# Other batches for the recurrent cell of a graph network: 2, seven of 4, and 2 tiles, each begun earlier

## The chip, the cores and the metric

The kernel runs on one core of a Trainium2 chip. The time of a run is the device time of that core in microseconds (us). The kernel before takes 762.07 us, the median of 3 runs (760.43 to 762.68). One further execution was profiled.

## What is computed

Two layers over a sparse graph of N = 4096 nodes with 128 features. The first weighs neighbours by distance, adds and normalises. The second, where the change lies, is this:

```python
node_support = node_adj_norm @ h
edge_output = _gru_cell(node_support, h, edge_Wih, edge_Whh, edge_bih, edge_bhh)
edge_support = _gat_head(h, node_adj_norm, edge_adj_norm, gat_W[0], gat_a[0])
for i in range(1, HEADS):                    # HEADS = 3
    edge_support = edge_support + _gat_head(h, node_adj_norm, edge_adj_norm, gat_W[i], gat_a[i])
edge_support = edge_support / HEADS
node_output = _gru_cell(edge_support, h, node_Wih, node_Whh, node_bih, node_bhh)
return de[:, None] * edge_output + dn[:, None] * node_output
```

with, in `_gru_cell`, `r = sigmoid(ir + hr)`, `z = sigmoid(iz + hz)`, `n = tanh(inn + r * hn)` and `(1 - z) * n + z * h`. Both adjacencies are the same matrix here. The result is added to h and each row is normalised. `_gat_head` is a softmax over a node's neighbours followed by a weighted sum.

## The kernel before

The first layer finds the edges of each row and leaves compact lists of them. The second layer, `second_layer` (L1422), goes over 32 tiles of 128 nodes. There is no scheduler: each engine has its own function `step(t)`, called for t = 0, 1, 2, ..., and the engines meet through semaphores. An engine takes its instructions strictly in the order in which they are written.

A tile t passes through these pieces.

- **Gathers** (GpSimd, `gather`, L1563 to L1570): five indirect DMAs a tile fetch the rows of the neighbours from `node_table`. GpSimd runs ahead, with eight buffers. Between gathers it computes `power` (L1572 to L1576), the reciprocal root for a batch's normalisation, placed 14 steps after that batch's `begin` in the count of the gathers.
- **Softmax** (step t): VectorE multiplies the gathered logits into slots (`edge_logits`, L1603, one step ahead), TensorE sums them to rows (`row_logits`, L2011, bank psL), VectorE adds a mask (L1616) and goes on with the softmax (L1621 to L1646). TensorE brings the maxima back to the edges in step t + 1 (`to_edges`, L2034, bank psM) and VectorE makes the coefficients (L1656 to L1678).
- **Weighted sums** (TensorE step t + 3, L2023, bank psS), copied to supT by ScalarE (`keep_sums`, L1915).
- **Recurrent cells** (GRU), on batches of tiles. The lists `batches` (L1441) and `begin` (L1442) say which tiles make batch k and in which step it begins. Each engine asks `stages(t, ...)` (L1446) which batches are at which offset o = t - begin[k], and in which order it is to serve them. Two cells, j = 0 and 1, share their banks.

The offsets are these. TensorE (L2099 to L2114): o = 0 `support` (L2056, bank psN) and the reset gate of cell 0 (psR); 1 the two parts of the new state (psW) and the update gate (psZ) of cell 0; 2 and 3 the same for cell 1; 6 `turn_rows` (L2089), which turns the finished batch back into rows, in psN. ScalarE (L1979 to L1995): 0 `keep_support` (L1926) and the reset gate (L1935); 1 `from_state` (L1942) and the update gate (L1949); 2 reset gate, `from_state` of cell 1 and `new_state` of cell 0 (L1956); 3 update gate; 4 `new_state` of cell 1; 13 `normalise` (L1962). VectorE (L1763 to L1797): 2 `candidate` of cell 0 (L1692, L1697); 3 and 4 that of cell 1, then `blend` of cell 0 (L1704, L1708); 5 `blend` of cell 1 and `collect` (L1715, L1718, L1723); 6 and 7 `pair`: two rows each of the sum with h, the statistics and the variance (L1733, L1738, L1741, L1751); 12 `shifts` (L1758).

`keep_support(k)` waits until cell 1 of batch k - 1 has read nsT for its update gate; `turn_rows(k)` waits for `collect` of batch k; `support(k)` waits until the rows of batch k - 2 have left psN. SyncE loads h for a batch and stores its rows (L1532 to L1557).

Before, the batches begin in steps 7, 11, ... , 39: seven of four tiles, then two of two. The last step is 51.

Of the kernel before, what the change touches and what calls it, by code (L numbers as in the profile page):

```python
# [25 lines left out]
P = 128  # L26
# [17 lines left out]
RECS = REC * CHUNKS + 1  # L44
# [1377 lines left out]
def second_layer(nc, ctx, sb, ps, sem, m, w, table_d, padded_d, out):  # L1422
# [15 lines left out]
    SIDE = WINDOWS // 2  # L1438
    BATCH = 4
    WIDE = BATCH * P  # L1440
    batches = [(4 * k, 4) for k in range(7)] + [(28, 2), (30, 2)]  # L1441
    begin = [4 * k + 7 for k in range(9)]  # L1442
    LAST = begin[-1] + 12
    batch_of = {a + i: k for k, (a, n) in enumerate(batches) for i in range(n)}

    def stages(t, *offsets):  # L1446

        return [(k, o) for o in offsets for k in range(len(batches)) if begin[k] + o == t]
# [27 lines left out]
    oT = place(WIDE)  # L1476
# [6 lines left out]
    psL = ps("psL3", [P, 512], F32, ctx)  # L1483
    psM = ps("psM3", [P, 512], F32, ctx)
    psN = ps("psN3", [P, WIDE], F32, ctx)
# [2 lines left out]
    psW = ps("psW", [P, 2, WIDE], F32, ctx)  # L1488
    psI, psH = psW[:, 0, :], psW[:, 1, :]
    pbias = psN[:, 0:8]  # L1490
    rows_l = [bank[:, 0:SUB * GROUPS * HEADS].rearrange("p (s q k) -> p s q k", q=GROUPS, k=HEADS)
              for bank in (psR, psZ)]

# [93 lines left out]
    def _(dve):  # L1587
# [138 lines left out]
        def rows_of(k, i, part):  # L1726

            a, n = batches[k]
            h = H[:, a + i, :]
            if part == 0:  # L1730
                dve.wait_ge(s_tr, k + 1)
                dve.wait_ge(s_back[k % 2], 16 * (k // 2 + 1))
                last = dve.scalar_tensor_tensor(h, psN[:, i * P:(i + 1) * P], m["rec_all"][:, a + i, RECS - 1:RECS], h,  # L1733
                                                ALU.mult, ALU.add)
                ch.mark(last)
            elif part == 1:
                ch.wait()
                ch.mark(dve.bn_stats(st[:, i, :], h))  # L1738
            else:
                ch.wait()  # L1740
                ch.mark(dve.bn_aggr(mv[:, k % 4, i, :], st[:, i, :]))  # L1741
# [18 lines left out]

        def gru(t):

            for k, o in stages(t, 12, 2, 3, 4, 5, 6, 7):  # L1763
                if o == 12:
                    shifts(k)
                elif o == 2:
                    candidate(k, 0, 0)
                    yield
                    candidate(k, 0, 1)
                    yield  # L1770
                elif o == 3:
                    candidate(k, 1, 0)
                    yield
                elif o == 4:
                    candidate(k, 1, 1)
                    yield
                    blend(k, 0, 0)
                    yield
                    blend(k, 0, 1)
                    yield  # L1780
                elif o == 5:
                    blend(k, 1, 0)
                    yield
                    blend(k, 1, 1)
                    yield
                    collect(k, 0)
                    yield
                    collect(k, 1)
                    yield
                    collect(k, 2)  # L1790
                    yield
                elif o == 6:
                    pair(k, 0)
                    yield
                elif o == 7:
                    pair(k, 2)
                    yield  # L1797
# [96 lines left out]
    def _(act):  # L1894
# [71 lines left out]
        def step(t):  # L1966
            if t < NT:
                act.wait_ge(s_lgt, t + 1)
                act.activation(E[:, t % 2, :, :], L[:, t % 2, :, :], ACT.Exp).then_inc(s_p, 1)  # L1969
            if 3 <= t < NT + 3:  # L1970
                keep_sums(t - 3)
            if 1 <= t <= NT:
                b = (t - 1) % 2
                act.wait_ge(s_le, t)
                act.activation(pe3[:, b, :], le[:, b, :], ACT.Exp).then_inc(s_pe, 1)
                node_sum(t - 1)
            if t < NT - 1:
                distances(t + 1)
            for k, o in stages(t, 13, 0, 1, 2, 3, 4):  # L1979
                if o == 13:  # L1980
                    normalise(k)
                elif o == 0:
                    keep_support(k)
                    reset_gate(k, 0)
                elif o == 1:
                    from_state(k, 0)
                    update_gate(k, 0)
                elif o == 2:
                    reset_gate(k, 1)
                    from_state(k, 1)  # L1990
                    new_state(k, 0)
                elif o == 3:
                    update_gate(k, 1)
                elif o == 4:
                    new_state(k, 1)  # L1995
# [7 lines left out]
    def _(pe):  # L2003
# [44 lines left out]
        def support(k):  # L2048
            n = width(k)
            pe.wait_ge(s_supc, batches[k][0] + batches[k][1])  # L2050
            if k == 0:
                pe.wait_ge(s_b8, 1)
            if k >= 2:
                pe.wait_ge(s_var, k - 1)
            for i in range(HEADS):
                last = pe.matmul(psN[:, 0:n], w["gatW"][:, i, :], supT[:, k % 3, i + 1, 0:n],  # L2056
                                 start=(i == 0), stop=(i == HEADS - 1))
            last.then_inc(s_ns, 1)
# [22 lines left out]

        def turn_rows(k):
            pe.wait_ge(s_o, k + 1)
            if k + 1 < len(batches):
                pe.wait_ge(s_nsc, k + 2)
            else:
                pe.wait_ge(s_var, k)
            for i in range(batches[k][1]):
                last = pe.transpose(psN[:, i * P:(i + 1) * P], oT[:, i * P:(i + 1) * P], m["ident"][:, :])  # L2089
            last.then_inc(s_tr, 1)  # L2090

        def step(t):
            if t < NT:
                row_logits(t)
            if 3 <= t < NT + 3:
                weighted_sums(t - 3)
            if 1 <= t <= NT:
                to_edges(t - 1)
            for k, o in stages(t, 6, 0, 1, 2, 3):  # L2099
                if o == 6:  # L2100
                    turn_rows(k)
                elif o == 0:
                    support(k)
                    reset_gate(k, 0)
                elif o == 1:
                    from_state(k, 0)
                    from_input(k, 0)
                    update_gate(k, 0)
                elif o == 2:
                    reset_gate(k, 1)  # L2110
                    from_state(k, 1)
                else:
                    from_input(k, 1)
                    update_gate(k, 1)  # L2114

        for r in range(ROUNDS):
            for s in range(SUB):
                last = pe.matmul(rows_l[r][:, s, :, :].rearrange("p q k -> p (q k)"), U[:, r, s * P:(s + 1) * P],
                                 comb[:, :, :].rearrange("p q k -> p (q k)"), start=True, stop=True)
            last.then_inc(s_l2, 1)  # L2120
        for n, s in ((0, s_wt1), (2, s_wt2)):
            if n:
                pe.wait_ge(s_wc, 1)
            for i in range(2):
                for g in range(3):
                    last = pe.transpose(psW[:, i, g * P:(g + 1) * P], raw[:, n + i, g, :], m["ident"][:, :])
# [329 lines left out]
```

## Time and profile before

| | |
|---|---|
| runs | 760.43, 762.07, 762.68 us |
| profiled execution | 759.68 us, its span 758.0 us |
| busy in the span | TensorE 543.5, VectorE 636.9, ScalarE 503.0, GpSimd 491.4 us |
| second layer | first gather at 475.69 us, last weighted sums end at 721.24 us |
| end of the last rows' normalisation | 752.2 us |

The span lies 1.68 us inside the time of its run. In the rows, times count from the start of the span. One engine's row gives start and duration; two neighbouring rows can overlap a little, because the next instruction enters while the last one drains. A row's "[1.69 <-DMA ...]" is idle time before it and what ended it.

### The profile page before, as it was taken

How to read it: one execution, taken by the hardware profiler on the slowest of the kernel's cores; microseconds unless marked ns; L12 is line 12 of the kernel's file. 1: busy time of each engine (PE TensorE's matmuls, PEld its weight loads, DVE VectorE, ACT ScalarE, POOL GpSimd, SP SyncE). 2: the span in 40 equal slices, each digit the busy share in tenths (PEclk: the TensorE clock that was granted, in tenths of full speed). 3: DMA queues.
4: the chain of work that ended last, by engine and by line, in shares of the span. 5: the costliest groups of instructions: out<-in, count | busy, mean ns of one | idle time of the engine just before them, and what ended most of it. 6: DMA issues, size and time to landing. Idle time of an engine off the chain costs nothing. (4 is left out here: it accounts for less than half of the span.)

```text
span 758.0 us, 13463 instructions
## 1 busy us (share of the span) xinstructions
PE 543.5 (72%) x3703; PEld 421.4 (56%) x3703; DVE 636.9 (84%) x1712; ACT 503.0 (66%) x1116; POOL 491.4 (65%) x698
## 2 busy tenths in 40 slices
PE   4656675767566675766667593246999999999982
PEld 4655565656456564655557452145666666566661
DVE  2799999999999999999999923356789999999865
ACT  1677888888888878888888711034665666766744
POOL 2047878787878787878787730677777777775010
PEclk9756758686877766767675797558999999999997
DMA  9864757575657475757575411233322223322001
GB/s 299 163 233 151 239 170 239 168 239 168 226 181 241 165 240 167 233 173 236 171 241 166 98 30 7 43 68 64 68 53 62 52 64 74 64 62 50 22 15 42
DMA packets 52518, 103.23 MB, mean 136 GB/s; under 512 B 16083, under 2 KB 43238, under 8 KB 48358
## 3 DMA queue, kind: packets, MB, share of 16 engines
q1 hardware_dynamic: 42214, 81.12, 31.8%
q0 software_dynamic: 10240, 21.32, 13.5%
q8 instruction: 32, 0.52, 0.3%
q14 instruction: 32, 0.26, 0.1%
HBM read 96.05 MB, written 6.36 MB: 135 GB/s over the span
## 5 line engine op out<-in xcount | busy, mean ns | idle before, releaser
L513 POOL DMA_INDIRECT G<-messages,idx x160 | 161.2, 1008 | 86.9 <-DVE idx L653 51.8
L1568 POOL DMA_INDIRECT maskT<-node_table,idx_all x160 | 164.6, 1029 | 74.2 <-issue 47.5
L741 ACT ACTIVATE maskT<-psT 128x1024 bf16 (+1 forms) x128 | 130.6, 1020 | 42.7 <-PE psT L875 42.4
L875 PE MATMUL psT<-identb,sg 128*128 128x128 bf16 x1024 | 98.2, 254 | 84.4 <-ACT sg L734 81.9
L592 DVE FIND_INDEX8 pos<-pay,A 128x8 uint32<-128x1024 f32 x128 | 155.3, 1214 | 0.0
L734 ACT ACTIVATE sg<-A 128x1024 bf16<-128x1024 f32 x128 | 134.8, 1053 | 6.6 <-issue 4.5
L875 PEld LDWEIGHTS psT<-identb,sg 128*128 128x128 bf16 x1024 | 77.2, 116 | 105.8 <-ACT sg L734 95.0
L492 POOL TENSOR_SCALAR S<-iota,rec_all,wt 128x64 f32<-128x64 f32 x180 | 101.6, 574 | 0.0
L2023 PE MATMUL psS<-maskT 128*128 128x256 f32 x384 | 96.5, 404 | 0.2
L2023 PEld LDWEIGHTS psS<-maskT 128*128 128x128 f32 x384 | 74.3, 200 | 13.1 <-issue 1.8
L908 PE MATMUL psY<-G,S 128*64 128x129 f32 x384 | 64.6, 427 | 0.0
L888 PE MATMUL psE<-pay,Q 128*128 128x91 f32 x320 | 57.4, 344 | 8.5 <-DVE pay L672 8.5
L888 PEld LDWEIGHTS psE<-pay,Q 128*128 128x128 f32 x320 | 54.1, 258 | 10.0 <-DVE pay L672 9.9
L904 PE MATMUL psY<-eye,yT 128*128 128x129 f32 x64 | 24.0, 476 | 49.5 <-issue 45.3
L908 PEld LDWEIGHTS psY<-G,S 128*64 128x64 f32 x384 | 51.8, 219 | 7.1 <-issue 7.0
L1905 ACT ACTIVATE maskT<-maskT,rec_all 128x64 f32<-128x64 f32 x192 | 48.8, 332 | 0.1
L1969 ACT ACTIVATE maskT<-maskT 128x48 f32<-128x48 f32 x32 | 7.7, 240 | 59.4 <-DVE maskT L1624 57.9
L1678 DVE TENSOR_TENSOR maskT<-maskT 128x576 f32<-128x576 f32 x64 | 45.5, 751 | 0.1
L2011 PEld LDWEIGHTS psL<-maskT 128*64 128x64 f32 x384 | 20.4, 149 | 43.4 <-DVE maskT L1603 25.2
L904 PEld LDWEIGHTS psY<-eye,yT 128*128 128x128 f32 x64 | 15.7, 304 | 51.4 <-issue 51.1
L1575 POOL TENSOR_TENSOR maskT<-maskT,power 128x4 f32<-128x4 f32 (+1 forms) x9 | 9.1, 1011 | 53.6 <-DVE maskT L1751 53.5
L2011 PE MATMUL psL<-maskT 128*64 128x48 f32 x384 | 24.4, 240 | 24.6 <-DVE maskT L1624 19.4
(214 smaller groups left out, 1236.1 us busy)
## 6 DMA issues: line engine op xcount, KB each, us to landing
A<-in_adj SPq DMA_DIRECT2D x32, 2048.0 KB
G<-messages,idx POOLq DMA_INDIRECT x160
maskT<-node_table,idx_all POOLq DMA_INDIRECT x160, 2.6
messages<-maskT SPq DMA_DIRECT2D x8, 258.0 KB, 6.5
mt<-messages SPq DMA_DIRECT2D x32, 64.5 KB, 9.2
maskT<-in_x SPq DMA_DIRECT2D x8, 256.0 KB, 5.1
node_table<-hrow SPq DMA_DIRECT2D x32, 64.0 KB
A<-node_table SPq DMA_DIRECT2D x7, 256.0 KB, 3.4
```

The lines of the kernel that those rows point to most:

```text
L492: last = pool.tensor_scalar(S[:, b, v, :], m["iota"][:, side * HALF:(side + 1) * HALF], m["rec_all"][:, t, RROW * CHUNKS + c:RROW * CHUNKS ...
L513: pool.indirect_dma_start(G[:, b, c, :], None, msg_d[:, :], bass.IndirectOffsetOnAxis(ap=idx[:, b, c:c + 1], axis=0))\
L592: find = lambda g: dve.max_index(pos[:, 8 * g:8 * g + 8], best(g), seg(g))
L734: act.activation(sg[:, g % 2, :], m["A"][:, b * N + g * SEGW:b * N + (g + 1) * SEGW], ACT.Sign, accum_out=m["signs"][:, t, g:g + 1]).then_ ...
L741: act.activation(m["maskT"][:, 8 * g:8 * g + 8, bass.ds(t * P, P)], psT[:, g % 2, :].rearrange("p (j i) -> p j i", i=P), ACT.Copy, scale=f ...
L875: last = pe.transpose(psT[:, g % 2, j * P:(j + 1) * P], sg[:, g % 2, j * P:(j + 1) * P], m["identb"][:, :])
L888: last = pe.matmul(psE[:, b, c * SENT:(c + 1) * SENT].rearrange("p (g y) -> p g y", y=7), Q[:, c * P:(c + 1) * P], pay[:, b, :].rearrange( ...
L908: last = pe.matmul(psY[side * HALF:(side + 1) * HALF, b, 0:SUM], S[:, b, v, :], G[:, b, v - side, :], start=False, stop=(v % 3 == 2))
L1568: pool.indirect_dma_start(G[:, t % GB, c, :], None, padded_d[:, :], bass.IndirectOffsetOnAxis(ap=e["idx"][:, t, c:c + 1], axis=0))\
L1678: last = dve.tensor_tensor(S[:, t % 3, first:first + SIDE, HALF:K4 * HALF].rearrange("p v (k i) -> p v k i", i=HALF), spread(R[:, t % 4, f ...
L1905: last = act.activation(S[:, t % 3, v, 0:HALF], R[:, t % 4, v, :], ACT.Copy, scale=value(t, chunk_of(v)))
L2023: last = pe.matmul(psS[:, side * wide:(side + 1) * wide], G[:, t % GB, chunk_of(v), 0:P], S[:, t % 3, v, :], start=(v % SIDE == 0), stop=( ...
```

## The change

The tiles are dealt out anew: batch 0 takes tiles 0 and 1, batches 1 to 7 take four tiles each and batch 8 takes tiles 30 and 31. Every batch begins in the third step after that of its last tile: 5, 9, 13, ..., 33, 35. The last step is 47 rather than 51. On TensorE, ScalarE and VectorE a batch that is further on is now served ahead of a later one in the same step. Rows of the last three batches are turned into psL, psM and psL, the banks of the softmax, which has ended by then; waits for psN change accordingly.

```diff
-    batches = [(4 * k, 4) for k in range(7)] + [(28, 2), (30, 2)]
-    begin = [4 * k + 7 for k in range(9)]
+    batches = [(0, 2)] + [(4 * k + 2, 4) for k in range(7)] + [(30, 2)]
+    begin = [a + n + 3 for a, n in batches]
...
+    LATE = len(batches) - 3
+    rows_at = [psN] * LATE + [psL, psM, psL]
...
-                last = dve.scalar_tensor_tensor(h, psN[:, i * P:(i + 1) * P], m["rec_all"][:, a + i, RECS - 1:RECS], h,
+                last = dve.scalar_tensor_tensor(h, rows_at[k][:, i * P:(i + 1) * P], m["rec_all"][:, a + i, RECS - 1:RECS], h,
...
-            for k, o in stages(t, 12, 2, 3, 4, 5, 6, 7):
+            for k, o in stages(t, 12, 5, 4, 3, 2, 7, 6):
...
-            for k, o in stages(t, 13, 0, 1, 2, 3, 4):
+            for k, o in stages(t, 13, 4, 3, 2, 1, 0):
...
-            if k >= 2:
+            if k:
+                pe.wait_ge(s_nsc, k)
+            if 2 <= k < LATE + 2:
                 pe.wait_ge(s_var, k - 1)
...
-            if k + 1 < len(batches):
+            if k < LATE:
                 pe.wait_ge(s_nsc, k + 2)
-            else:
-                pe.wait_ge(s_var, k)
+            elif k == len(batches) - 1:
+                pe.wait_ge(s_var, k - 1)
             for i in range(batches[k][1]):
-                last = pe.transpose(psN[:, i * P:(i + 1) * P], oT[:, i * P:(i + 1) * P], m["ident"][:, :])
+                last = pe.transpose(rows_at[k][:, i * P:(i + 1) * P], oT[:, i * P:(i + 1) * P], m["ident"][:, :])
...
-            for k, o in stages(t, 6, 0, 1, 2, 3):
+            for k, o in stages(t, 6, 3, 2, 1, 0):
```

New lines shift the line numbers of the kernel after: L1926 becomes L1928, L2043 becomes L2045, L2056 becomes L2060, L2089 becomes L2093.

On ScalarE a step of the steady part in which one batch is at offset 4 and the next at offset 0 reads, before:

```order
L1969 ACTIVATE maskT<-maskT 128x48
L1915 ACTIVATE maskT<-psS 128x2x4x64
L1975 ACTIVATE maskT<-maskT 128x15
L1905 ACTIVATE maskT<-maskT,rec_all 128x64 x6
L1898 ACTIVATE maskT<-iota,mid_all 128x640
L1926 ACTIVATE maskT<-psN 128x512
L1935 ACTIVATE maskT<-psR,bias 128x512
L1956 ACTIVATE maskT<-maskT,bias 128x512
```

The same step after:

```order
L1971 ACTIVATE maskT<-maskT 128x48
L1917 ACTIVATE maskT<-psS 128x2x4x64
L1977 ACTIVATE maskT<-maskT 128x15
L1907 ACTIVATE maskT<-maskT,rec_all 128x64 x6
L1900 ACTIVATE maskT<-iota,mid_all 128x640
L1958 ACTIVATE maskT<-maskT,bias 128x512
L1928 ACTIVATE maskT<-psN 128x512
L1937 ACTIVATE maskT<-psR,bias 128x512
```

`new_state` of cell 1 (L1956, now L1958) has moved ahead of the next batch's `keep_support` and reset gate.

On GpSimd the gathers (DMA) of the second layer and the roots between them stand thus before:

```order
L1568 DMA maskT<-node_table,idx_all 128x131 x105
L1575 TENSOR_TENSOR maskT<-maskT,power 128x4
L1568 DMA maskT<-node_table,idx_all 128x131 x20
L1575 TENSOR_TENSOR maskT<-maskT,power 128x4
L1568 DMA maskT<-node_table,idx_all 128x131 x20
L1575 TENSOR_TENSOR maskT<-maskT,power 128x4
L1568 DMA maskT<-node_table,idx_all 128x131 x15
```

and after:

```order
L1570 DMA maskT<-node_table,idx_all 128x131 x95
L1577 TENSOR_TENSOR maskT<-maskT,power 128x2
L1570 DMA maskT<-node_table,idx_all 128x131 x20
L1577 TENSOR_TENSOR maskT<-maskT,power 128x4
L1570 DMA maskT<-node_table,idx_all 128x131 x20
L1577 TENSOR_TENSOR maskT<-maskT,power 128x4
L1570 DMA maskT<-node_table,idx_all 128x131 x20
L1577 TENSOR_TENSOR maskT<-maskT,power 128x4
L1570 DMA maskT<-node_table,idx_all 128x131 x5
```

A fourth root now stands ahead of the last tile's five gathers.

On TensorE, from the last weighted sums (L2023) on, the program before reads:

```order
L2023 MATMUL psS<-maskT 128x256 x6
L2045 MATMUL psW<-maskT,A 128x512
L2043 MATMUL psZ<-yT,A 128x512
L2045 MATMUL psZ<-maskT,A 128x512
L2056 MATMUL psN<-maskT,A 128x256 x3
L2043 MATMUL psR<-yT,A 128x256
L2045 MATMUL psR<-maskT,A 128x256
L2043 MATMUL psW<-yT,A 128x256
L2045 MATMUL psW<-maskT,A 128x256
L2043 MATMUL psZ<-yT,A 128x256
L2045 MATMUL psZ<-maskT,A 128x256
L2089 MATMUL psN<-eye,maskT 128x128 x4
```

and after:

```order
L2025 MATMUL psS<-maskT 128x256 x6
L2045 MATMUL psW<-yT,A 128x512
L2047 MATMUL psW<-maskT,A 128x512
L2045 MATMUL psZ<-yT,A 128x512
L2047 MATMUL psZ<-maskT,A 128x512
L2093 MATMUL psL<-eye,maskT 128x128 x4
L2045 MATMUL psR<-yT,A 128x512
L2047 MATMUL psR<-maskT,A 128x512
L2045 MATMUL psW<-yT,A 128x512
L2060 MATMUL psN<-maskT,A 128x256 x3
L2045 MATMUL psR<-yT,A 128x256
L2047 MATMUL psR<-maskT,A 128x256
```

At this place one batch of four (width 512) and the last one of two (width 256) are now in hand together; before, the last two batches, of two tiles each, come one after the other.

## Rows read from the trace of the kernel before

**Rows 1.** Busy time by stretch: PE, PEld, DVE, ACT, POOL, then granted clock, DMA.

```profile
660.00:680.00 20.00, 19.67 (x108) 12.01 (x107) 18.86 (x74) 12.41 (x37) 15.83 (x16) 1.00 0.33 72
```

**Rows 2.** Timeline of VectorE, first instruction of steps 17 and 29: start, duration.

```profile
603.78 0.20 DVE L1616 TENSOR_TENSOR maskT<-psL,nb_all 128x48 f32<-128x48 f32 x1
689.29 0.19 DVE L1616 TENSOR_TENSOR maskT<-psL,nb_all 128x48 f32<-128x48 f32 x1
```

**Rows 3.** Waits of VectorE, 575 to 689 us: total, times, longest.

```profile
DVE maskT L1704 <- ACT maskT L1956: 1.1, 4, 0.3
```

**Rows 4.** Timeline of VectorE, `edge_logits` of tiles 12, 29 and 31.

```profile
561.75 0.41 DVE L1603 TENSOR_TENSOR maskT<-slot_all,maskT 128x240 f32<-128x240 f32 x1 [1.69 <-DMA maskT<-node_table,idx_all]
...
682.05 0.40 DVE L1603 TENSOR_TENSOR maskT<-slot_all,maskT 128x240 f32<-128x240 f32 x1
...
697.26 0.40 DVE L1603 TENSOR_TENSOR maskT<-slot_all,maskT 128x240 f32<-128x240 f32 x1
```

**Rows 5.** Timeline of GpSimd: gathers number 0, 64, 69, a root, 105, 159.

```profile
475.69 1.04 POOL L1568 DMA_INDIRECT maskT<-node_table,idx_all  x1 [26.14 <-DMA node_table<-lk]
...
558.50 1.02 POOL L1568 DMA_INDIRECT maskT<-node_table,idx_all  x1 [0.30 <-issue]
...
564.83 0.94 POOL L1568 DMA_INDIRECT maskT<-node_table,idx_all  x1 [0.30 <-issue]
...
614.00 1.05 POOL L1575 TENSOR_TENSOR maskT<-maskT,power 128x4 f32<-128x4 f32 x1
615.24 1.02 POOL L1568 DMA_INDIRECT maskT<-node_table,idx_all  x1 [0.18 <-issue]
...
690.50 1.43 POOL L1568 DMA_INDIRECT maskT<-node_table,idx_all  x1 [0.30 <-issue]
```

**Rows 6.** Chain that ended last, TensorE's pieces: start, duration, what.

```profile
689.42 0.66 PE psN L2089 x4
...
702.41 2.68 PE psN L2056 x6
705.09 0.86 PE psR L2043 x2
...
709.40 0.11 PE psM L2034 x5
...
715.63 0.44 PE psN L2089 x4
...
718.65 2.59 PE psS L2023 x12
...
723.81 1.29 PE psN L2056 x6
```

**Rows 7.** Timeline of VectorE and ScalarE in the last 31 us.

```profile
727.12 0.69 DVE L1704 TENSOR_TENSOR maskT<-yT,maskT 128x512 f32<-128x512 f32 x1 [2.82 <-ACT maskT L1956]
...
730.53 0.42 DVE L1692 SCALAR_TENSOR_TENSOR maskT<-maskT 128x256 f32<-128x256 f32 x1
...
745.74 0.42 DVE L1704 TENSOR_TENSOR maskT<-yT,maskT 128x256 f32<-128x256 f32 x1
...
748.43 0.61 DVE L1733 SCALAR_TENSOR_TENSOR A<-psN,rec_all,A 128x128 f32<-128x128 f32 x2 [0.54 <-PE psN L2089]
...
750.16 0.17 DVE L1751 TENSOR_SCALAR maskT<-maskT 128x2 f32<-128x2 f32 x1
...
750.44 1.76 ACT L1962 ACTIVATE A<-A,maskT 128x128 f32<-128x128 f32 x4 [3.39 <-DVE maskT L1758]
```

**Rows 8.** Timeline of ScalarE, a gate of width 512 and one of 256.

```profile
723.85 0.69 ACT L1949 ACTIVATE maskT<-psZ,bias 128x512 f32<-128x512 f32 x1 [1.98 <-PE psZ L2045]
...
726.01 0.48 ACT L1935 ACTIVATE maskT<-psR,bias 128x256 f32<-128x256 f32 x1 [0.48 <-PE psR L2045]
```

**Rows 9.** DMA issues, 690 to 758 us: count, size, median us to landing.

```profile
out<-A SPq DMA_DIRECT2D x4, 256.0 KB, 2.3
...
out<-A SPq DMA_DIRECT2D x2, 128.0 KB, 1.8
```

## The prediction, made before the change was run

> **What bounds the kernel now.** I read four views, in this order. The busy time by stretch says that in the steady part of the second layer TensorE works 19.67 and VectorE 18.86 of 20 us at full clock, GpSimd 15.83 [rows 1]: look there for two engines that are both nearly full, so that removing work from one alone would bring little. VectorE's timeline gives the pace: its step 17 starts at 603.78 and its step 29 at 689.29, three periods of four steps in 85.5 us, 28.5 each [rows 2]. VectorE waits for nobody in that part, but for 0.3 us once in a period, in front of `blend` of cell 1 (L1704), for ScalarE's `new_state` [rows 3]. The third view is `edge_logits` against the gathers. Tile 12 is still taken the moment its rows land, after an idle 1.69 us; tiles 29 and 31 are not waited for [rows 4]. So the gathers pace the first dozen steps and VectorE the rest, but by a narrow margin: the last gather of tile 12 starts at 558.50 and lands at 561.75, 2.2 after its end [rows 4, 5]; the last of all starts at 690.50, ends at 691.93, so lands near 694.2, and is read at 697.26, a slack of 3.1. The last view is the chain from 718.65 on. The last weighted sums end at 718.65 + 2.59 = 721.24 [rows 6], and from there a chain of handovers runs through batches 6, 7 and 8 to the last variance at 750.16, the last normalised rows at 750.44 + 1.76 = 752.2 [rows 7] and the end of the span at 758.0, 5.8 later.
>
> **The change part by part.** The cells' work as a whole is the same: seven batches of four and two of two. What changes is when.
>
> *Start.* Batch 0 of two tiles is worked on in steps 5 to 11 rather than four tiles from 7 on. There VectorE and TensorE wait for gathers [rows 4], so I cost it at nothing on these engines. The cover is idle time such as the 1.69 us; if it were gone, up to the two tiles' cells on TensorE would be paid: 1.29 for the support and twelve pairs of products at half of the 0.86 that a pair of width 512 takes, 6.5 in all [rows 6]. The gathers themselves are slowed by the cells' presence, though: gathers 0 to 69 take 89.1 us, 1.29 each; gathers 69 to 159 take 125.7, less three roots 122.4, 1.36 each [rows 5]. With cells two steps (ten gathers) sooner, the stream loses 10 x 0.07 = 0.7. Bounds: 0, and 10 x 0.49 (690.50's 1.43 against 564.83's 0.94) = 4.9; I take 0.7, the mean.
>
> *Roots on GpSimd.* A fourth root now stands ahead of the last tile's gathers. One root shifts the next gather by 615.24 - 614.00 = 1.24, less the 0.18 that would be spent anyway: 1.1 [rows 5]. Bounds 0 (its slack is not used up) to 1.3.
>
> *ScalarE's order.* `new_state` of cell 1 now goes ahead of a copy and a gate of 0.69 each at most [rows 8]. The wait of 0.3 in rows 3 goes, five times (steps 14 to 30): -1.4 on VectorE's own line. What is late instead is `keep_support` and the reset gate by 0.7; their readers come two offsets later, so nothing.
>
> *Where step 31 starts.* VectorE's step 31 after has the place in the period that step 29 has before. It does two more tiles' softmax and two more tiles' cells, half a period: 689.29 + 14.25 = 703.5, less 1.4 is 702.1 by its own work. By the gathers: landed at 694.2 + 1.1 + 0.7 = 696.0, then from `edge_logits` to the next step 689.29 - 682.05 = 7.24 [rows 2, 4], less 0.3: 703.0. The later decides: 703.0.
>
> *Until the last weighted sums.* As before at 689.42, `turn_rows` starts 0.1 after that: 703.1. Then TensorE has, at rows 6's prices: turn 0.66, reset gate 1.72 (0.86 for two products, twice), half of the state 0.86; sums 2.6, psM 0.1, state and update gate 2.6; sums 2.6, support 2.7, reset gate 1.7; sums 2.6. That is 18.2: 721.3, against 721.24 before. Nothing gained here: four tiles' support is now ahead of the last sums where the before had a batch's end.
>
> *Tail.* Then state and update gate of batch 7, 3.4; turn of batch 6, 0.44; reset gate and state of cell 1, 2.6; batch 8's support and reset gate, 1.29 + 0.86; the rest of batch 7's cell 1, 2.6: 11.2 on TensorE without a gap, to 732.5. ScalarE's `keep_support` of batch 8 waits for exactly this end. Behind it stand, in order, its reset gate, batch 7's update gate, batch 8's state, batch 8's update gate (which needs a product that waits for batch 7's gate) and only then `new_state` of batch 7: 0.48 + 0.48 + 0.69 until the gate, 0.9 for the products of width 256, 0.48, 0.69 [rows 8]: 3.7 as a plain sum, some 3.5 since neighbours overlap. 736.0. From there VectorE is full: `blend` and `collect` of batch 7, 730.53 - 727.12 = 3.4; `candidate` of batch 8, 0.7; its first `blend`, 0.9; rows of batch 7, 1.7 (750.16 - 748.43); second `blend` and `collect`, 748.43 - 745.74 less the turn of about 0.5, 2.1; rows of 7 again, 1.8; rows of 8, 1.75 [rows 7]. That is 12.4: last variance at 748.4, 1.7 before the 750.16 of now.
>
> *Last rows.* `normalise` of batch 7 now has four tiles. In rows 7, four tiles in a row take 1.76 from 0.28 after the variance; six take about 2.6: 748.4 + 0.3 + 2.6 = 751.3, against 752.2. The store of batch 7 has 256 KB, which lands in 2.3 where 128 KB take 1.8 [rows 9]; it may hold up the last one: +0.2 (0 to 0.5). End of the span: 751.3 + 5.8 + 0.2 = 757.3.
>
> The sum: 757.3 against 758.0, -0.7. The profiled execution took 759.68, 1.68 above its span, so 759.0 after. It lies 2.4 below the median of the runs, 762.07; I carry the difference over: 761.4.
>
> **A rule weighed.** Rows 5 show gathers of 0.94 and of 1.43 us with the same work. The Trainium skill, "SBUF — State Buffer", on VectorE and GpSimd sharing a port pair, (section "SBUF: two separate sides"), says that the pair is locked for a whole VectorE instruction in a two-port mode or with two SBUF inputs, and that a GpSimd-issued DMA then waits for its descriptors. By that rule every piece of the cells on VectorE is a chance of a blocked gather, and cells moved into steps paced by gathers cost up to rival C's 765.6; without it the 0.7 falls out and the sum is 760.7. The trace agrees with it in its means, 1.29 against 1.36, and no row yet shows which pieces stretch a gather.
>
> **Rivals.**
> *B, VectorE and TensorE alone set the pace (faster).* If no gather decides, step 31 starts at 702.1, and TensorE's short waits for `collect` (turn 0.66 at 689.42 against 0.44 at 715.63 [rows 6], and the like) go too. TensorE's line then gives 718.9 for the last sums, 2.4 less than the forecast: 759.0. For it: the slack of 3.1 on the last gather. Against: 1.1 of root and 0.7 of slower gathers come off that, and VectorE's step wants it 1.2 sooner.
> *C, the gathers become the bound (slower).* VectorE's cells in steps 5 to 9 stretch the gathers of those steps as the 1.43 of gather 159 is stretched, where nothing has run ahead of them, and four roots follow [rows 5]. Each us that the last gather lands after 696.0 delays the end by a us; it decides from there. With all of the bound of 4.9 it lands 4.2 later: 765.6. For it: ten gathers do meet new VectorE work. Against: today only part of the gathers stretch, as the mean of 1.36 says.
> *D, the coupling of batches 7 and 8 is worse than worked out.* If TensorE falls to half clock after a short wait, or ScalarE's chain at 732.5 meets one more handover, the 3.5 becomes 5.5: 763.4. Against: TensorE has no gap between 721 and 732.
> *E, the tail gets a full four steps shorter.* It does not: eight VectorE pieces of width 512 simply replace those of width 256 and the total of cells is unchanged; I give it nothing apart from B.
>
> **How the numbers follow.** Forecast 0.55, B 0.25, C 0.12, D 0.08. The smallest change that can be told from none is 0.3%, 2.3 us: faster is below 759.8, slower above 764.4. The forecast has its own spread of some 2 us: 0.11 of its 0.55 is faster, 0.03 slower. B gives 0.17 faster, C 0.10 slower, D 0.02 slower. Sum: faster 0.28, same 0.57, slower 0.15. The range goes from 1.2 below B, 757.8, to 764.8, just short of C.
>
> **What would show it.** In the profile after: VectorE's wait for `new_state` in the steady part gone; `edge_logits` of tile 31 at 696 to 697, idle before it only if the gathers decide; last gather's end at 693 to 694; last weighted sums end at 720.5 to 722; TensorE unbroken to about 732.5; `new_state` of batch 7 done near 736; VectorE without gaps from there; last variance near 748.4 (all from the span's start, if the first layer takes as long as now). The prediction is wrong if the last sums end before 720 or after 723, if VectorE stands idle after 737, or if TensorE's clock falls ahead of 732.

## The result, and the profile after

The kernel after takes 758.0 us (median of 12 runs, 755.65 to 761.33), the kernel before 762.1 (median of 12 runs, the three of before among them). The ratio is 0.995 [0.993, 0.997]: faster by 4.1 us where 0.7 were forecast. The range held it by 0.2 only; the forecast's own size was off, and rival B's 759.0 is nearer. A time below 759.8 is what the prediction called faster, and it gave that 0.28.

The profiled execution seems to contradict this: its span is 758.8 us, longer than the 758.0 of before. The difference lies in the first layer, which the change doesn't touch. Its end can be read at the first gather of the second layer, before in [rows 5] at 475.69. GpSimd's timeline of the kernel after has that gather in its first line, and a root with the gathers behind it in the others:

```profile
480.51 1.04 POOL L1570 DMA_INDIRECT maskT<-node_table,idx_all  x1 [26.73 <-DMA node_table<-lk]
...
688.82 1.04 POOL L1577 TENSOR_TENSOR maskT<-maskT,power 128x4 f32<-128x4 f32 x1
690.05 1.09 POOL L1570 DMA_INDIRECT maskT<-node_table,idx_all  x1 [0.19 <-issue]
...
695.27 0.95 POOL L1570 DMA_INDIRECT maskT<-node_table,idx_all  x1 [0.30 <-issue]
```

In the fourteen profiled executions of this study that event fell between 475.5 and 482.0. So everything below counts from it. In the table, "last sums" is the end of the last weighted sums, "last variance" the start of VectorE's last variance (L1751 before, L1753 after):

| us after the first gather | before | after | difference added |
|---|---|---|---|
| step 15 of VectorE starts | 113.87 | 112.21 | -1.66 |
| step 31 starts | 227.63 | 224.99 | -0.98 |
| last sums | 245.55 | 243.22 | +0.31 |
| last variance | 274.47 | 270.54 | -1.60 |
| end of the span | 282.31 | 278.29 | -0.09 |

The last gather starts 214.76 after the first, before 214.81. In the list of VectorE's waits from 560 to 700 us `new_state` (L1958) no longer appears; the rows of a gather do, though mostly early in that stretch (between 575 and 695 it is one wait of 0.4). Columns: total, times, longest.

```profile
DVE maskT L1605 <- DMA maskT<-node_table,idx_all: 1.9, 3, 1.3
```

The busy time by stretch, in the form of [rows 1], has VectorE at 19.05 where it had 18.86:

```profile
660.00:680.00 20.00, 19.94 (x100) 12.34 (x99) 19.05 (x68) 14.10 (x40) 16.05 (x15) 1.00 0.29 60
```

TensorE is the fuller engine. In the same form (the length of the stretch, then TensorE first; VectorE third), three stretches of the kernel before: from 30 to 60 us after the first gather, from there to step 15, from step 15 to step 31.

```profile
505.69:535.69 30.00, 24.06 (x138) 18.90 (x137) 19.81 (x80) 13.73 (x44) 22.99 (x24) 0.81 0.29 61
535.69:589.56 53.87, 53.87 (x294) 34.34 (x293) 45.46 (x169) 34.00 (x97) 41.69 (x41) 1.00 0.28 62
589.56:703.32 113.76, 112.77 (x603) 70.85 (x602) 106.69 (x388) 73.73 (x209) 82.46 (x79) 1.00 0.27 60
```

The same three in the kernel after:

```profile
510.51:540.51 30.00, 25.01 (x166) 20.18 (x164) 20.26 (x81) 14.76 (x47) 22.79 (x24) 0.91 0.31 69
540.51:592.72 52.21, 50.35 (x277) 32.83 (x274) 44.70 (x167) 33.42 (x97) 40.32 (x40) 1.00 0.27 57
592.72:705.50 112.78, 112.62 (x608) 70.93 (x606) 106.82 (x389) 73.27 (x208) 82.66 (x79) 1.00 0.29 61
```

Between steps 15 and 31 TensorE is idle for 0.99 before and 0.16 after (the profile models where a matmul ends, so its share may be a little too high). So with the wait for `new_state` gone TensorE is full here, and VectorE alone can't be called what sets the pace of this part. The number behind the counts is TensorE's granted clock: 1.00 is its full level, 0.50 its half one, and 0.81 and 0.91 are means of parts at both.

Steps 15 and 31 in VectorE's timeline, and `edge_logits` of tile 31 (L1605), which waits for nobody:

```profile
592.72 0.20 DVE L1618 TENSOR_TENSOR maskT<-psL,nb_all 128x48 f32<-128x48 f32 x1
...
698.67 0.39 DVE L1605 TENSOR_TENSOR maskT<-slot_all,maskT 128x240 f32<-128x240 f32 x1
...
705.50 0.20 DVE L1618 TENSOR_TENSOR maskT<-psL,nb_all 128x48 f32<-128x48 f32 x1
```

In the tail, the chain of waits has TensorE's pieces, from the last sums (end 723.73) to the last product of batch 7 (734.05 + 0.87 = 734.92). This is the unbroken stretch of 11.2 us:

```profile
721.14 2.59 PE psS L2025 x12
...
723.73 0.86 PE psW L2045 x2
...
730.18 1.29 PE psN L2060 x6
...
734.05 0.87 PE psZ L2047 x2
```

The timeline of ScalarE and VectorE behind it shows the chain of the forecast: `keep_support` of batch 8 (L1928), its reset gate (L1937), batch 7's update gate (L1951), batch 8's state and update gate, `new_state` of batch 7 (L1958), and VectorE's `blend` (L1706) waiting for it:

```profile
735.01 0.39 ACT L1928 ACTIVATE maskT<-psN 128x256 f32<-128x256 f32 x1 [3.50 <-PE psZ L2047]
735.29 0.47 ACT L1937 ACTIVATE maskT<-psR,bias 128x256 f32<-128x256 f32 x1
735.64 0.69 ACT L1951 ACTIVATE maskT<-psZ,bias 128x512 f32<-128x512 f32 x1
...
737.56 0.47 ACT L1951 ACTIVATE maskT<-psZ,bias 128x256 f32<-128x256 f32 x1 [0.86 <-PE psZ L2047]
737.93 0.71 ACT L1958 ACTIVATE maskT<-maskT,bias 128x512 f32<-128x512 f32 x1
...
738.67 0.69 DVE L1706 TENSOR_TENSOR maskT<-yT,maskT 128x512 f32<-128x512 f32 x1 [1.00 <-ACT maskT L1958]
...
751.05 0.17 DVE L1753 TENSOR_SCALAR maskT<-maskT 128x2 f32<-128x2 f32 x1
...
751.34 2.41 ACT L1964 ACTIVATE A<-A,maskT 128x128 f32<-128x128 f32 x6 [0.28 <-DVE maskT L1760]
```

### The profile page after: what moved, and what is told of

The parts are those of the page before. It is cut to its first block and busy times, and to the rows that moved or that the text cites. A ratio compares the mean times of both kernels' runs of the same rounds, so it can differ in the third digit from the quotient of the medians.

```text
span 758.8 us, 13464 instructions
## 1 busy us (share of the span) xinstructions
PE 535.4 (71%) x3703; PEld 411.2 (54%) x3703; DVE 640.6 (84%) x1712; ACT 502.8 (66%) x1116; POOL 490.2 (65%) x698
## 5 line engine op out<-in xcount | busy, mean ns | idle before, releaser
L875 PE MATMUL psT<-identb,sg 128*128 128x128 bf16 x1024 | 95.1, 249 | 86.5 <-ACT sg L734 84.1
L875 PEld LDWEIGHTS psT<-identb,sg 128*128 128x128 bf16 x1024 | 74.8, 113 | 107.7 <-ACT sg L734 96.6
L2025 PE MATMUL psS<-maskT 128*128 128x256 f32 x384 | 94.2, 397 | 0.4
L2025 PEld LDWEIGHTS psS<-maskT 128*128 128x128 f32 x384 | 72.7, 195 | 12.8 <-issue 2.4
L888 PE MATMUL psE<-pay,Q 128*128 128x91 f32 x320 | 54.0, 329 | 7.5 <-DVE pay L672 7.4
L888 PEld LDWEIGHTS psE<-pay,Q 128*128 128x128 f32 x320 | 50.7, 244 | 9.4 <-DVE pay L672 9.1
```

What stands on the lines that cost most here:

```text
L875: last = pe.transpose(psT[:, g % 2, j * P:(j + 1) * P], sg[:, g % 2, j * P:(j + 1) * P], m["identb"][:, :])
L888: last = pe.matmul(psE[:, b, c * SENT:(c + 1) * SENT].rearrange("p (g y) -> p g y", y=7), Q[:, c * P:(c + 1) * P], pay[:, b, :].rearrange( ...
L2025: last = pe.matmul(psS[:, side * wide:(side + 1) * wide], G[:, t % GB, chunk_of(v), 0:P], S[:, t % 3, v, :], start=(v % SIDE == 0), stop=( ...
```

## The experiments

The theory was that ScalarE's order and the earlier begins give the gain, in two places: the steady part and the tail. The rivals were that the new batches and their banks give it (fewer handovers in the tail), and that the gathers nearly bound it.

**1. ScalarE's order alone, on the kernel before.**

```diff
-            for k, o in stages(t, 13, 0, 1, 2, 3, 4):
+            for k, o in stages(t, 13, 4, 3, 2, 1, 0):
```

> The kernel before with one edit: ScalarE serves the batch that is further on first (offsets 4, 3, 2, 1, 0 instead of 0 to 4); batches, begins, banks and the other engines' orders are as before. From its first gather to the end of its span the kernel before takes 282.3 us in its profile, the changed one 278.3. Theory A (the new order on ScalarE, not the new batches, brings the gain): the wait of 0.3 us a period in the steady part goes (-1.0 to -1.4), and in the tail new_state of batch 6 no longer stands behind a reset gate that waits for TensorE (it starts at 726.38 though its input is there at 722.9), -3.4; so 276 to 279, and 4 to 6 us less than before in the timed runs. Theory B (the batches bring the gain, by fewer handovers in the tail): only the steady part's 1.0 to 1.4, so 281 to 281.5.

Measured: 758.22 us, ratio 0.9928 [0.9907, 0.9948]; 279.29 from the first gather (before 282.31). One line gives the whole gain. The steady part from step 15 to 31 takes 112.69, before 113.76: the wait in [rows 3], four times in its stretch, is gone. More comes from the tail, 26.31 against 28.92 from the last sums to the last variance, which the forecast had not seen. In the kernel before, VectorE's last piece of `candidate` of batch 6 (L1697) is done at 722.9, but `new_state` (L1956) starts at 726.38:

```profile
722.21 0.69 DVE L1697 TENSOR_TENSOR maskT<-maskT,psW 128x512 f32<-128x512 f32 x1
...
726.38 0.71 ACT L1956 ACTIVATE maskT<-maskT,bias 128x512 f32<-128x512 f32 x1
...
739.37 0.43 DVE L1704 TENSOR_TENSOR maskT<-yT,maskT 128x256 f32<-128x256 f32 x1 [2.17 <-ACT maskT L1956]
```

It stood in the queue behind the reset gate of batch 7 in [rows 8] (726.01), which waited for its product on TensorE, and VectorE was idle for 2.82 [rows 7]. The last line above is the same case once more, for batch 7. With the order turned, in experiment 1, it starts 1.5 after the same piece is done, ahead of `keep_support` (L1926), and VectorE waits 0.88:

```profile
725.53 0.69 DVE L1697 TENSOR_TENSOR maskT<-maskT,psW 128x512 f32<-128x512 f32 x1
...
727.76 0.71 ACT L1956 ACTIVATE maskT<-maskT,bias 128x512 f32<-128x512 f32 x1
728.47 0.39 ACT L1926 ACTIVATE maskT<-psN 128x256 f32<-128x256 f32 x1
728.50 0.69 DVE L1704 TENSOR_TENSOR maskT<-yT,maskT 128x512 f32<-128x512 f32 x1 [0.88 <-ACT maskT L1956]
```

The wait for batch 7 is gone altogether. In all, VectorE's waits between the last sums and the last variance add up to 6.1 before (2.82, 0.58, 2.17, 0.54) and 3.5 here (0.88, 0.17, 1.66, 0.78): that difference is the tail's 2.6.

**2. The kernel after with the old order until step 29.**

```diff
-            for k, o in stages(t, 13, 4, 3, 2, 1, 0):
+            for k, o in stages(t, *((13, 0, 1, 2, 3, 4) if t < NT + 1 - 3 else (13, 4, 3, 2, 1, 0))):
```

> The changed kernel with one edit: up to step 29 ScalarE serves its batches in the old order, the tail has the new one. Theory A and B agree here on what the order is worth in the steady part: 0.25 to 0.3 us in each of four or five periods, so 279.3 to 279.8 us from the first gather to the end against 278.3, the wait of VectorE for new_state back in the profile. A rival, that the steady part's 2.6 us of gain come from gathers that are stretched less often and not from the order: 278.3 plus or minus 0.4, though with that wait back.

Measured: 761.63 us, ratio 0.9968 [0.9952, 0.9984]; 279.53, +1.24 on the kernel after. Its tail is untouched (27.33), from step 15 to 31 it takes 114.01 rather than 112.78, and the wait is back. VectorE's waits in its steady part:

```profile
DVE maskT L1706 <- ACT maskT L1958: 1.0, 4, 0.3
```

So the wait costs what it shows, some 0.3 us in each period of four steps.

**3. Every root twice on GpSimd.** The first four roots are computed a second time, into a scratch tile.

```diff
+            if k < 4:
+                pool.tensor_tensor(scratch[:, 4 * k:4 * k + 4], m["iota"][:, 1:5], m["power"][:, 0:4], ALU.pow)
```

> The changed kernel with a second root of the same size, on a scratch tile, beside each of the four that stand between gathers (ahead of tiles 19, 23, 27 and 31). It delays the gathers by 1.1 us each time. If the gathers pace the step at their place, as my prediction had it, edge_logits of tile 31 waits for its DMA and the second layer gets 3 to 4 us longer (281.5 to 282.3 from the first gather). If VectorE alone paces the steady part and the gathers have slack, 0 to 1 us longer; edge_logits of tile 31 is now read 0.2 us after I reckon its landing, so I expect the first.

Measured: 764.06 us, ratio 1.0008 [0.999, 1.0025]; 282.85, +4.56. The last gather starts at 219.3 rather than 214.76, and step 31 comes 4.5 later. VectorE's waits from step 17 to step 31 (590 to 705 us):

```profile
DVE maskT L1608 <- DMA maskT<-node_table,idx_all: 4.5, 4, 1.3
```

There is one wait behind each second root, and already the first, with some 1.1 added, is 0.82. So gathers decide as soon as the stream gets later by less than one root: the end of rival C's mechanism is real, the slack is small, and the change didn't use it up. How small shows in the last gather too. Here its rows are taken as they land, 3.3 after its start; in the kernel after they are read 3.4 after it.

**4. Batch 8 begins in step 37, not 35.**

```diff
-    begin = [a + n + 3 for a, n in batches]
+    begin = [a + n + 3 for a, n in batches[:-1]] + [37]
```

> The changed kernel with the last batch begun in step 37, four after the one before it, rather than in 35. Batches 7 and 8 are then no longer coupled on ScalarE. If this coupling (3.7 us from the end of batch 7's last product to the start of its blend) costs what the chain says, its removal gives it back and the later begin takes about as much: 277.5 to 279.5 us from the first gather. If the early begin of the last batch is what shortens the tail, it gets longer by one handover of a batch of two, 3 to 6 us: 281 to 284.

Measured: 759.58 us, ratio 0.9945 [0.9923, 0.9966]; 278.26, tail 27.48 against 27.32. Batch 7's `blend` starts 11.8 us after the last sums' end (724.26), 3.1 sooner than in the kernel after (738.67 - 723.73 = 14.9). What this gives comes back in waits of VectorE behind it, of which the longest is for batch 8's gated state:

```profile
736.08 0.69 DVE L1706 TENSOR_TENSOR maskT<-yT,maskT 128x512 f32<-128x512 f32 x1
...
743.85 0.43 DVE L1694 SCALAR_TENSOR_TENSOR maskT<-maskT 128x256 f32<-128x256 f32 x1 [1.38 <-ACT maskT L1944]
```

The coupling of batches 7 and 8 (rival D) is no worse than a separate begin.

**5 and 6. `new_state` of batch 7, then its `blend` too, two and one steps earlier.** Number 5 moves the call on ScalarE from offset 4 to the end of offset 2; number 6 also moves VectorE's `blend` of cell 1 from offset 5 to offset 4, for this batch alone. The cut shows number 5.

```diff
...
                     new_state(k, 0)
+                    if k == len(batches) - 2:
+                        new_state(k, 1)
...
-                elif o == 4:
+                elif o == 4 and k != len(batches) - 2:
```

> The changed kernel with new_state of cell 1 of batch 7 moved ahead of keep_support of batch 8 on ScalarE. In the changed kernel it starts 3.0 us after the end of batch 7's last product, behind five pieces, though its input is there a us before that end. If this queue on ScalarE sets when blend of batch 7 starts (738.67), that goes to the end of candidate of batch 8, 737.6: -1.0 us, 277.3 us from the first gather to the end against 278.3. If something else follows right behind (TensorE's products of batch 8, or the last rows), 0 to -0.3.

> As the run before (new_state of batch 7 early on ScalarE), and on VectorE blend of cell 1 of batch 7 now stands ahead of candidate of cell 0 of batch 8. VectorE should then be busy from about 734 on without the waits of 1.16 and 1.00 us in front of candidate and blend: -2.0 to -2.3 us, 276.0 to 276.3 us from the first gather. If VectorE is not what bounds the tail from there, but the chain of batch 8 through TensorE and ScalarE, no more than the run before gives.

Measured, number 5: 755.39 us, ratio 0.9909 [0.9887, 0.9932]; tail 26.22 (-1.1), in all 277.88. Number 6: 755.28 us, ratio 0.9901 [0.9871, 0.9932]; tail 25.02 (-2.3), in all 275.59. By their medians number 5 is already as fast as number 6; the profiled executions part them in the tail, by 1.2. Both are faster than the kernel before beside them. The kernel after was timed in other calls, where its medians are 2.6 to 2.9 above these; the intervals of the ratios touch or overlap, so by the times alone this lead is not sure. VectorE's timeline of number 6 has `blend` (L1706, L1710) of batch 7 wait for nobody. Two waits are left in the tail, both in front of `candidate` of batch 7: 3.42 for cell 0 and the 1.42 below for cell 1:

```profile
730.16 0.69 DVE L1694 SCALAR_TENSOR_TENSOR maskT<-maskT 128x512 f32<-128x512 f32 x1 [1.42 <-ACT maskT L1950]
...
734.70 0.68 DVE L1706 TENSOR_TENSOR maskT<-yT,maskT 128x512 f32<-128x512 f32 x1
735.53 0.69 DVE L1710 SCALAR_TENSOR_TENSOR maskT<-maskT 128x512 f32<-128x512 f32 x1
...
747.91 0.17 DVE L1753 TENSOR_SCALAR maskT<-maskT 128x2 f32<-128x2 f32 x1
```

**7. All begins two steps later, with the new batches and orders.**

```diff
-    begin = [a + n + 3 for a, n in batches]
+    begin = [a + n + 5 for a, n in batches]
```

> The changed kernel with every begin two steps later (7, 11, ..., 35, 37), so that only the dealing out of tiles, the banks and the orders differ from before. In the changed kernel step 15 of VectorE starts 112.2 us after the first gather, before at 113.9. Theory S (the cells' early begin fills VectorE's waits for gathers, up to step 12): step 15 at 113.5 to 114.5, step 31 at 226.3 to 227.0, and the whole second layer 1.5 to 4 us longer than the changed one (280 to 282.3), the tail having two more steps. Rival (the gain at the start has to do with which gathers happen to be stretched): step 15 at 112 to 113, the whole at most 1.5 us longer.

Measured: 763.54 us, ratio 1.003 [1.0008, 1.0053]; 282.86, +4.57. Without the early begins nothing of the gain is left in the whole. The expectation's marker was badly chosen, though: step 15 starts at 109.83, sooner, since less of the cells' work lies before it (VectorE is busy for 72.8 until there, in the kernel after for 78.3); the tail is longer instead (34.19 against 27.32). So this run doesn't say how the gain at the start comes about. The last gather starts at 212.94, the earliest of all fourteen executions.

**8. The new order in the tail only, on the kernel before.**

```diff
-            for k, o in stages(t, 13, 0, 1, 2, 3, 4):
+            for k, o in stages(t, *((13, 0, 1, 2, 3, 4) if t < NT + 1 else (13, 4, 3, 2, 1, 0))):
```

> The kernel before with ScalarE's new order from step 33 on only; steps 0 to 32 as before. The order on the kernel before as a whole gave 279.3 us from the first gather (before: 282.3), with step 31 of VectorE at 227.2 against 227.6 and the tail from the last weighted sums to the last variance 26.3 against 28.9. If the order's worth in the tail (2.6 us) is its own, the tail is 26.3 here too and the whole 279.3 to 280.1, VectorE's wait for new_state of 0.3 a period being back. If the tail's gain needs the steady part's, the tail stays above 27.5.

Measured: 758.76 us, ratio 0.9946 [0.9918, 0.9974]. The tail takes 26.05 (-2.9), from step 15 to 31 it is the 113.74 of before. That is the clean split of the order's gain: 2.6 to 2.9 in the tail, 1.0 to 1.2 in the steady part. Its profiled execution as a whole is only 1.5 shorter than that of before, as its step 15 came 1.5 later.

**9 and 10. The kernel after and experiment 1 once more, side by side,** with no further edit.

> The changed kernel itself, so that it, the kernel before and the two further versions of this call are timed side by side. From the first gather to the end of the span 278.0 to 278.6 us, step 15 of VectorE at 111.8 to 112.9 us after the first gather; 0.5% faster than before.

> The kernel before with ScalarE's new order alone, a second time, beside the changed kernel. If the batches and begins add something of their own to the order, the changed kernel is the faster by about 1 us (279.3 against 278.3 from the first gather, step 15 at 114 to 115 against 112); in the timed runs of two separate calls it was 0.7% faster than before where the changed one was 0.5%, which would have it the other way round.

Measured: 758.13 us, ratio 0.9932 [0.9911, 0.9953], and 759.2 us, ratio 0.9936 [0.9919, 0.9953]. The means of the two profiled executions each, from the first gather:

| us | order alone (1, 10) | after (and 9) | difference |
|---|---|---|---|
| until step 15 | 114.12 | 112.51 | -1.6 |
| until step 31 | 112.70 | 112.77 | +0.1 |
| until the last sums | 17.92 | 18.23 | +0.3 |
| until the last variance | 26.31 | 27.33 | +1.0 |
| until the end | 7.82 | 7.75 | -0.1 |

The new batches, begins and banks win 1.6 until step 15 and give 1.3 back later: nothing that the times can tell.

**11 and 12. More of the tail moved.** Number 11 is number 6 with the input part and the update gate of batch 7's cell 1 ahead of batch 8's support on TensorE. Number 12 is number 11 with two more changes on VectorE: `collect` of batch 7 stands right behind its `blend`, and from step 36 on the second pair of a batch's rows goes ahead of `candidate` (in step 36 that of batch 6 ahead of batch 7's cell 1). The cut shows the second:

```diff
-            for k, o in stages(t, 12, 5, 4, 3, 2, 7, 6):
+            for k, o in stages(t, *((12, 5, 4, 3, 2, 7, 6) if t < 36 else (12, 5, 4, 7, 3, 2, 6))):
```

> The kernel with new_state and blend of batch 7 moved ahead (275.6 us from the first gather), and on TensorE the last two products of batch 7 (from_input, update_gate of cell 1) ahead of batch 8's support and reset gate. They end 2.15 us sooner. If VectorE bounds the tail, it gains at most the 0.2 us for which blend now waits for the update gate: 275.2 to 275.6. If TensorE's chain bounds it, up to 2 us: 273.5 to 274.

> As the run before, and on VectorE from step 36 on the second pair of rows of batch 6 stands ahead of candidate of batch 7's cell 1, and collect of batch 7 ahead of candidate of batch 8. Now VectorE waits 1.42 us for that candidate's input while the rows lie ready. If VectorE bounds the tail that wait goes: -1.4 us, 274.0 to 274.4 from the first gather. If the chain of batch 7 through TensorE bounds it, nothing: 275.2 to 275.6.

Measured, number 11: 759.66 us, ratio 0.9936 [0.9914, 0.9958]; tail 24.97, as in number 6. Its total of 277.31 is longer because its step 31 came 1.8 later, in the part that its edits don't touch; its times are longer than number 6's too, and why is open. Number 12: 757.05 us, ratio 0.9906 [0.9887, 0.9925]; tail 25.21, a miss. The wait of 1.42 for cell 1 of batch 7 went, and two others came. In the timeline of ScalarE and VectorE of number 12, the update gate (L1960) stands behind the reset gate of batch 8 (L1946), which waits for TensorE, and `blend` waits 1.28 for it; later a product is 0.53 late:

```profile
736.63 0.47 ACT L1946 ACTIVATE maskT<-psR,bias 128x256 f32<-128x256 f32 x1 [0.48 <-PE psR L2058]
737.00 0.68 ACT L1960 ACTIVATE maskT<-psZ,bias 128x512 f32<-128x512 f32 x1
737.71 0.69 DVE L1710 SCALAR_TENSOR_TENSOR maskT<-maskT 128x512 f32<-128x512 f32 x1 [1.28 <-ACT maskT L1960]
...
742.06 0.42 DVE L1699 TENSOR_TENSOR maskT<-maskT,psW 128x256 f32<-128x256 f32 x1 [0.53 <-PE psW L2058]
```

It is the queue of experiment 1 once more: a ready piece behind one that waits for another engine.

## Why the prediction was right or wrong

*Start.* "I cost it at nothing on these engines" was wrong by sign: step 15 comes 1.6 to 1.7 sooner, as much as the tail gives. The nine executions with the early begins have it at 111.8 to 113.5, the four with the old ones at 113.7 to 115.4. The reason given, that VectorE and TensorE wait for gathers there, holds for VectorE alone: in the kernel before TensorE has no gap from 535.69 (step 7) to step 15, in the kernel after it has 1.9. Two explanations are left. Either TensorE's work for the cells now fills its own gaps ahead of that point and is gone from the stretch in which it is full. Or its clock gives the gain: from 30 to 60 us after the first gather the granted clock is 0.86 to 0.93 in the nine and 0.73 to 0.82 in the four (experiment 7: 0.83). The kernel before and experiment 8 run the same program up to step 32 and differ there by 0.08 (0.81 and 0.73) and by 1.5 in step 15. No run parts the two, so the cause of this gain is open.

*The gather stream, +0.7, and the root, +1.1.* Against the kernel before neither showed. The last gather started 0.05 sooner; in the seven others with one root a batch and the early begins in steps 5 to 33 it started at 213.7 to 215.4. But the kernels with the old batches scatter as much (214.8 to 217.2). Experiment 7, with the cells two steps later and three roots ahead of the last gather instead of four, has it at 212.94, 1.8 sooner than the kernel after, which is as much as the two terms together. So one execution speaks for them, and the comparison with before doesn't show why they are missing there. The Trainium skill ("SBUF — State Buffer", section "SBUF: two separate sides") states the lock for a VectorE instruction in a two-port mode, and for one with two SBUF inputs only against a GpSimd instruction that reads SBUF; the prediction left that condition out. No run here shows which pieces stretch a gather.

*ScalarE's order, -1.4.* Right in place and near in size: -1.0 to -1.2 (experiments 1, 2, 8). But the same edit's larger part, in the tail, was not priced. The forecast looked at the wait of 0.3 in [rows 3] and passed over the 2.82 in front of the first row of [rows 7]. In its sum of the tail it left `new_state` behind the other pieces on ScalarE and didn't ask what that order cost before.

*Where step 31 starts.* This is the step that failed: forecast -0.3, measured -2.64 (experiment 9: -2.07). "The later decides: 703.0" took the gathers' line; from step 15 on nothing waited for them. VectorE's own line, 702.1, is 226.4 from the first gather, still 1.4 and 0.8 later than measured. It adds half a period of 14.25 to the old step 29 in full and so has nothing of the start's gain; that this makes up the difference is inferred, not shown.

*Until the last weighted sums.* 18.23 measured from step 31, 18.2 worked out.

*Tail.* Its length came out in all parts: TensorE 11.2 for 11.2, ScalarE's chain 3.75 (734.92 to 738.67) for 3.5, VectorE 12.38 for 12.4, in all 27.3 for 27.1. Its reason did not. Experiment 1 gets -2.6 by the order alone, so the new batches cost 1.0 of what the order gives. They leave VectorE less other work in the tail but more waits, 7.0 (3.42, 1.41, 1.16, 1.00) rather than 3.5. The largest stands right behind the last sums, in front of batch 7's first `candidate`. The coupling of batches 7 and 8 makes only the last two, and without it the tail is no shorter (experiment 4).

*Last rows.* Six tiles took 2.41 for 2.6, but the +0.9 for this and +0.2 for the store did not reach the end: from the last variance to the end it is 7.84 before and 7.75 after. The 5.8 behind the last rows was not a constant, since the rows don't decide the end (see the last section).

*The signs of being wrong.* They were given from the span's start for a first layer as long as before, so 4.82 is to be taken off the times of the kernel after. The last sums then end at 718.9, ahead of 720: by this sign the prediction was wrong, and for the step named above. `edge_logits` of tile 31 is at 693.9 rather than 696 to 697. The other two held: VectorE's last wait ahead of the last variance ends at 733.9, and TensorE's granted clock is 1.00 until the end of batch 7's last product.

*The rivals.* B was right that no gather decides and came nearest, 759.0. Its 718.9 for the last sums is even the measured one, but by luck: step 31 starts 1.4 sooner than its 702.1, and TensorE's waits behind it got no shorter (18.2 measured, 16.8 by its account). C did not happen; experiment 3 shows that late gathers would decide, not that the cells make them late. D was wrong (experiment 4), though it was ScalarE's chain that made room for experiments 5 and 6. E's nothing was right for the batches, by experiments 9 and 10.

## What to carry to other kernels

On an in-order engine, ask of each piece that waits for another engine what stands ready behind it; serving the batch that is furthest on first was worth 0.6 to 0.7% here, by one line, and the miss of experiment 12 was of the same kind. Work moved into the gaps of an earlier stage can count twice in the forecast: it costs nothing there, and it leaves the later stage. Which engine has gaps there is to be read for each one: VectorE's waits for gathers said nothing of TensorE, which had no gap from step 7 on. Where an unchanged stage runs first, compare from an event at its end.

## What was not expected of the hardware

- The first layer, identical in all kernels, ended at 475.53 and at 480.51 in two profiled executions of the same kernel, while the tails of these two agreed within 0.01 us (27.33, 27.32). Spans can so rank two kernels the wrong way round.
- The end of the span comes 7.74 to 7.84 us after the last variance in all fourteen executions, whether four or six tiles are normalised behind it. Counted from the end of the last normalised rows it is 5.70 to 5.80 with the old batches and 5.04 to 5.14 with the new ones. What ends last is a drain on GpSimd's queue, an instruction at the close of its part of the program. It starts with the last root, some 0.2 after the last variance, and takes 7.35 us in all fourteen. Its line in the kernel before, then that in the kernel after (duration in ns as least, median and longest, then start in us):

```profile
L194 POOLq DRAIN  x1: 7353/7353/7353, 750.4 to 750.4; - x1
...
L194 POOLq DRAIN  x1: 7353/7353/7353, 751.3 to 751.3; - x1
```

SyncE, which has waited for the last store, stands ready before that and waits 3.4 us more before and 2.5 after. So rows and stores behind the last variance had that much room, and a longer last normalisation was free. What the drain waits for the trace doesn't show, and an earlier last root on GpSimd was not tried.
